# Attention and FFN block on 8 cores: two-part fp32r scores, two heads in the two 64-row halves of TensorE's array, and each step ordered by array mode

## The chip, the cores and the metric

The program runs on the 8 cores of one Trainium2 chip. Each core takes 2 of the 16 batch elements and has all weights; the cores do not talk to each other. The time is the device time in microseconds of the slowest core, and lower is better.

## The reference, cut to what matters

```python
# x: (16, 1024, 256), 16 heads of 16 dimensions
qkv = layernorm(x) @ W_qkv + b_qkv
attn = einsum('bhqd,bhkd->bhqk', q, k) * 0.25        # causal mask, softmax over k
out = einsum('bhqk,bhkd->bhqd', softmax(attn), v)
x = x + layernorm(out @ W_out + b_out)
h = relu(layernorm(x) @ Wq1.T + b1)                  # Wq1, Wq2: weights quantised to -1, 0, 1
x = x + layernorm(h @ Wq2.T + b2)
```

Everything is float32, and a sum over 16 dimensions per score needs more than one bf16 product.

## The kernel before

A core works through its two batch elements in four segments, called opening, first, last and closing. The stages of different elements overlap: while the attention of one element runs, the projections of the next and the FFN of the previous one are put in between. One Python list of items per segment sets the order, and each engine walks the same list and does its own part of each item, so the list is the program order of every engine. The function `trip` makes the list: it has slots, one for each exponential, and a table `PLAN` says in which slot the other items stand.

The heads go in 4 groups of 4. For a group and a chunk `c` of 512 queries there are these items:

- `s` (L1355, with the causal mask L1358): scores with queries on the partitions, which serve only to find each row's maximum. TensorE writes a bank of PSUM from the ring `ring_d` (3 banks, 4 in the opening and in first, where `facc` is the fourth), and VectorE reduces it (L1129). A bank holds one head of 512 or 384 keys, two of 256, or four of 128.
- `split` and `nm`: VectorE splits the maximum in bf16 parts, TensorE transposes them (L1365), VectorE copies them to `nmT` (L1156), and a DMA from SyncE (L861) puts them as further rows under the queries in `qst`.
- `st` (L1321): scores again, with keys on the partitions and the maximum subtracted by those further rows. TensorE writes `ring_a` (3 banks), and ScalarE takes the exponential (L1044) to `probs`. A step has four of these, one for each head, for one tile of 128 keys against 512 queries (fewer on the diagonal).
- `mask`: GpSimd zeroes the upper triangle of a diagonal step (L971).
- `pv` (L1337), two steps behind: probabilities times values for the four heads, in the four 32-column strips of the array, into `acc`.

Precision comes from splitting. `q` and `k` are split in three bf16 parts (HI, MID, LO). Twelve DMAs per group and chunk (`stack_part`, L791) copy six pairs of parts under each other, 6 x 16 = 96 rows, and 3 more rows hold the maximum, so that one matmul of 96 or 99 rows does all six products. HI is made by ScalarE (L1068), the rest by VectorE (`rest`, L1189), MID by ScalarE (L1075), and LO by VectorE or, in first, by GpSimd (the items `ql`, L771). The other products (qkv, output, FFN) use fp32r operands split in two parts; they and the fp32 transposes use the whole array.

In all there are 96 steps: 384 `st` matmuls, of which 192 have 512 columns and 64 each have 384, 256 and 128; 384 `s` matmuls in the same sizes; and 256 mask matmuls of 128 columns.

Of the kernel before, what the change touches and what calls it, by code (L numbers as in the profile page):

```python
# [31 lines left out]
F32 = mybir.dt.float32  # L32
# [7 lines left out]
P = 128  # L40
# [8 lines left out]
ROW_MAX, ROWS = 96, 99  # L49

TWO_MINUS_ONES = float(np.array([0xBF80BF80], np.uint32).view(np.float32)[0])
# [10 lines left out]
QL_LAG = 3  # L62
# [6 lines left out]
HW_STACKS, SPLITS = 7, (0, 0)  # L69
HW_STACKS_1 = 10  # L70
# [14 lines left out]
POOL_QL = ("first",)  # L85
# [8 lines left out]
DR, AR, PT, HB, RB, RQ = {"opening": 4, "first": 4, "last": 3, "closing": 3}, 3, 3, 3, 3, 2  # L94
# [80 lines left out]
def score_units(tiles):  # L175

    units = []
    for i in range(tiles):
        for k0 in range(0, (i + 1) * P, BANK):
            w = min(BANK, (i + 1) * P - k0)  # L180
            n = 1 if w == 3 * P else max(1, BANK // w)
            units += [(i, k0, w, list(range(j, j + n))) for j in range(0, GROUP, n)]
    return units


def trip(name, units, chunks):
# [57 lines left out]
    def scores(g, c, first, last, split, *nm):  # L244
# [4 lines left out]
        for i, u in enumerate(units_of):  # L249
            put(first + (last - first) * i / len(units_of), ("s", g, u))  # L250
        for step in range(3):
            put(split + SPLIT_LAG * step, ("split", g, c, step))
# [3 lines left out]
    def qk(half, *starts):  # L256

        for (c, w), m in zip(((c, w) for c in range(2) for w in range(2)), starts):
            put(m, ("qk", half, c, w))
            put(m + LO_LAG, ("lo", "qk", half, c, w))  # L260
            put(m + QL_LAG, ("ql", half, c, w))
# [30 lines left out]
    for m in range(n_slots):  # L292
        if has_b:
            p, j = divmod(m, GROUP)
            g, s = sequence[p]
            items.append(("st", g, s, j))
            if j == GROUP - 1:
                items.append(("mask", g, s))
                if p >= PV_LAG:
                    items.append(("pv", *sequence[p - PV_LAG]))  # L300
                elif name == "last":
                    items.append(("pv", -1, p - PV_LAG + last_steps))
        elif m < PV_LAG:
            items.append(("pv", -1, m - PV_LAG + last_steps))
        items += slots[m]
# [3 lines left out]
def unit_steps(units):  # L309
# [20 lines left out]
def opening(units, next_units):  # L330

    items = []
    for kind, *key in OPENING:
        if kind == "X":
            items.append((key[0], "X", 1, key[1]))
        elif kind == "s":
            items.append(("s", 4, units[key[0]]))
        elif kind == "s0":
            items.append(("s", 0, next_units[key[0]]))
        elif kind == "split":  # L340
            items += [("split", *key, step) for step in range(3)] if len(key) == 2 else [("split", *key)]
# [8 lines left out]
def transformer_block(nc, x, w_qkv, b_qkv, w_out, b_out, w1, b1, w2, b2, out):  # L350
# [36 lines left out]
    def counted(what, item, name):  # L387
# [19 lines left out]
        if what == "ql":  # L407
            return item if kind == "ql" else None
# [5 lines left out]
    COUNTED = ("d", "d_take", "a_claim", "a", "a_act", "a_dve", "hi", "ql", "ln_x", "ln_c")  # L414
# [61 lines left out]
    with ctx:  # L476
# [12 lines left out]
        ident_bf = sb("ident_bf", [P, P], BF16)  # L489
        mask_bf = sb("mask_bf", [P, P], BF16)  # L490
# [23 lines left out]
        qc = sb("qc", [P, 3, T], BF16)  # L514
        kc = sb("kc", [P, 3, T], BF16)
        rest = sb("rest", [P, RQ, BANK], F32)
# [4 lines left out]
        qst = [sb(f"qst{i}", [ROWS, CH, GROUP, BANK], BF16) for i in range(2)]  # L521
# [976 lines left out]
```

## Time and profile before

| | |
|---|---|
| median of 3 runs | 439.79 us (438.61 to 440.45) |
| profiled execution, span of its slowest core | 438.2 us |
| spans of the 8 cores | 430.8 to 438.2 us |
| busy: PE / DVE / ACT / POOL | 393.0 / 328.6 / 270.0 / 170.8 us |
| mean granted TensorE clock by core | 0.962 to 0.980 |

A profiled execution's own time is its span; the median of the runs is 1.6 us above it. PE is TensorE's matmuls and PEld its weight loads, DVE is VectorE, ACT is ScalarE, POOL is GpSimd, and SPq is SyncE's DMA queue. A matmul's own duration contains the drain of the array, which overlaps the next matmul, so the cost of a matmul in a stream is read from the distance between two starts.

### The profile page before, as it was taken

How to read it: one execution, taken by the hardware profiler on the slowest of the kernel's cores; microseconds unless marked ns; L12 is line 12 of the kernel's file. 1: busy time of each engine (PE TensorE's matmuls, PEld its weight loads, DVE VectorE, ACT ScalarE, POOL GpSimd, SP SyncE). 2: the span in 40 equal slices, each digit the busy share in tenths (PEclk: the TensorE clock that was granted, in tenths of full speed). 3: DMA queues.
4: the chain of work that ended last, by engine and by line, in shares of the span. 5: the costliest groups of instructions: out<-in, count | busy, mean ns of one | idle time of the engine just before them, and what ended most of it. 6: DMA issues, size and time to landing. Idle time of an engine off the chain costs nothing.

```text
span 438.2 us, 10876 instructions; the slowest of 8 cores (430.8 to 438.2 us)
## 1 busy us (share of the span) xinstructions
PE 393.0 (90%) x2947; PEld 235.7 (54%) x2947; DVE 328.6 (75%) x705; ACT 270.0 (62%) x586; POOL 170.8 (39%) x260
## 2 busy tenths in 40 slices
PE   5757889998799999999999989999999999887991
PEld 5745535443245555553465436657666663276991
DVE  2556786889599776888879998878787765657663
ACT  0561026765677677676667776855565767747861
POOL 5543024286665733411214344113444235505242
PEclk9696879999899999999999999999999999999997
DMA  6942310017121102202700021014201000100011
GB/s 179 237 79 74 104 43 2 1 53 165 28 68 46 39 1 64 69 18 62 171 15 3 15 84 51 3 44 127 74 4 50 1 1 2 50 1 1 3 49 48
DMA packets 27112, 23.32 MB, mean 53 GB/s; under 512 B 5760, under 2 KB 26688, under 8 KB 27056
## 3 DMA queue, kind: packets, MB, share of 16 engines
q1 hardware_dynamic: 26704, 22.17, 18.5%
q8 instruction: 28, 0.46, 0.5%
q0 software_dynamic: 352, 0.46, 0.4%
q14 instruction: 28, 0.23, 0.2%
HBM read 7.74 MB, written 2.10 MB: 22 GB/s over the span
## 4 chain that ended last, share of the span: by engine, by line
PE 69%; DVE 8%; issue 6%; DMA 5%; POOL 4%; SPq 3%; ACT 3%; ACTq 0%; DVEq 0%; POOLq 0%
PE acc L1337 13%; PE ring_a L1321 13%; PE ring_d L1355 12%; PE ring_a L1451 5%; PE facc L1466 5%; PE ring_d L1281 5%; PE ring_d L1413 3%; SPq L791 3%; PE ring_d L1358 3%; PE ring_d L1397 2%; DVE pm L1129 2%; PE facc L1355 2%; DVE stats L1251 2%; DMA kst<-kc 2%; POOL rstd L985 1%
## 5 line engine op out<-in xcount | busy, mean ns | idle before, releaser
L1044 ACT ACTIVATE probs<-ring_a 128x512 f32<-128x512 f32 (+3 forms) x384 | 171.3, 494 | 96.9 <-PE ring_a L1321 94.8
L1129 DVE TENSOR_REDUCE pm<-ring_d 128x1 f32<-128x512 f32 (+3 forms) x257 | 159.0, 655 | 24.1 <-PE ring_d L1358 13.3
L1321 PE MATMUL ring_a<-qst,kst 99*128 99x512 bf16 (+3 forms) x384 | 120.8, 335 | 5.5 <-ACT probs L1044 2.5
L1355 PE MATMUL ring_d<-kst,qst 96*128 96x512 bf16 (+3 forms) x331 | 100.6, 335 | 10.4 <-DMA qst<-qc 4.4
L971 POOL TENSOR_SCALAR_AFFINE_SELECT probs<-probs 128x512 f32<-128x512 f32 x64 | 42.2, 661 | 102.5 <-ACT probs L1044 102.3
L1337 PE MATMUL acc<-probs,v 128*17 128x512 f32 (+3 forms) x768 | 80.8, 494 | 0.1
L1321 PEld LDWEIGHTS ring_a<-qst,kst 99*128 99x128 bf16 x384 | 36.2, 99 | 52.0 <-issue 36.2
L1355 PEld LDWEIGHTS ring_d<-kst,qst 96*128 96x128 bf16 x331 | 32.9, 100 | 52.3 <-issue 43.5
L1358 PE MATMUL ring_d<-mask_bf,ident_bf 128*128 128x128 bf16 x226 | 44.8, 225 | 0.0
L1129 DVE TENSOR_REDUCE pm<-facc 128x1 f32<-128x512 f32 (+3 forms) x47 | 30.7, 654 | 5.4 <-PE facc L1358 3.2
L1466 PE MATMUL facc<-w2T,h_hi 128*128 128x256 f32 x128 | 30.5, 319 | 3.5 <-DVE h_lo L685 3.0
L663 ACT ACTIVATE r<-ring_a,b_col 128x256 f32<-128x256 f32 x54 | 22.6, 469 | 17.2 <-PE ring_a L1451 16.8
L982 POOL TENSOR_SCALAR var<-mv 128x2 f32<-128x2 f32 (+1 forms) x20 | 6.7, 333 | 62.3 <-DVE mv L1258 62.2
L685 DVE TENSOR_TENSOR h_lo<-r,h_hi 128x512 fp32r<-128x512 f32 x32 | 24.4, 764 | 5.9 <-ACT h_hi L677 5.9
L1337 PEld LDWEIGHTS acc<-probs,v 128*17 128x17 f32 x768 | 12.9, 95 | 24.1 <-issue 22.7
L1466 PEld LDWEIGHTS facc<-w2T,h_hi 128*128 128x128 f32 x128 | 20.6, 190 | 9.3 <-issue 7.9
L1358 PEld LDWEIGHTS ring_d<-mask_bf,ident_bf 128*128 128x128 bf16 x226 | 22.8, 101 | 5.1 <-issue 0.5
L1466 PE MATMUL facc<-w2T,h_lo 128*128 128x256 f32 x128 | 25.4, 280 | 0.0
L1251 DVE BATCH_NORM_STATS2 stats<-y 128x6 f32<-128x256 f32 x48 | 17.9, 416 | 4.8 <-POOL y L698 3.2
L1466 PEld LDWEIGHTS facc<-w2T,h_lo 128*128 128x128 f32 x128 | 19.6, 188 | 0.0
L985 POOL TENSOR_TENSOR rstd<-var,half_neg 128x2 f32<-128x2 f32 (+1 forms) x22 | 19.4, 882 | 0.1
L1355 PE MATMUL facc<-kst,qst 96*128 96x512 bf16 (+3 forms) x53 | 18.7, 365 | 0.8 <-DVE pm L1129 0.4
(173 smaller groups left out, 622.4 us busy)
## 6 DMA issues: line engine op xcount, KB each, us to landing
qst<-qc SPq DMA_DIRECT2D x93, 64.0 KB, 2.5
kst<-kc SPq DMA_DIRECT2D x92, 64.0 KB, 2.5
xin<-x SPq DMA_DIRECT2D x4, 512.0 KB, 6.0
xin<-x SPq DMA_DIRECT2D x2, 1024.0 KB, 6.5
out<-y SPq DMA_DIRECT2D x3, 512.0 KB, 2.9
y<-L_ffn_W SPq DMA_DIRECT2D x1, 1024.0 KB, 8.4
vst<-L_attn_W_qkv SPq DMA_DIRECT2D x6, 128.0 KB, 5.5
hat_y<-L_ffn_W SPq DMA_DIRECT2D x1, 512.0 KB, 9.3
```

The source lines that it names most:

```text
L663: op = nc.scalar.activation(dst, src, ACT.Relu, bias=bias)
L685: ops.tensor_tensor(h_lo[:, u % HB, :, :], r[:, u % RB, :, :], h_hi[:, u % HB, :, :].bitcast(F32), ALU.subtract).then_inc(h_lo_done, 1)
L971: nc.gpsimd.affine_select(out=diag, in_=diag, compare_op=ALU.is_ge, fill=0.0, base=0, pattern=[[0, GROUP], [1, P]], channel_multiplier=-1) ...
L985: nc.gpsimd.tensor_tensor(rstd[:, e, 0:t], var[:, e, 0:t], half_neg[:, 0:t], ALU.pow).then_inc(ln_sems["rstd"][k], 1)
L1044: nc.scalar.activation(probs[seg.step(g, s) % PT][:, j, off:BANK], bank[:, off:BANK], ACT.Exp, scale=SCALE).then_inc(a_taken, 1)
L1129: nc.vector.tensor_reduce(pm[:, k0 // BANK, i, js[0]:js[-1] + 1], bank[:, 0:w * len(js)].rearrange("p (j w) -> p j w", w=w), AX_X, ALU.max ...
L1251: op = nc.vector.bn_stats(stats[:, e, i, :], src[:, t0 + i, :])
L1321: nc.tensor.matmul(bank[:, off:BANK], kst[g % 2][:, j, P * kt:P * (kt + 1)], qst[g % 2][:, c, j, off:BANK], start=True, stop=True).then_in ...
L1337: mm = nc.tensor.matmul(acc[QUAD * j:QUAD * j + HD + 1, off:BANK], v[:, kt, GROUP * (g % NG) + j, 0:HD + 1], probs[seg.step(g, s) % PT][:, ...
L1355: mm = nc.tensor.matmul(bank[:, n * w:(n + 1) * w], qst[g % 2][0:ROW_MAX, i // CT, j, P * (i % CT):P * (i % CT + 1)], kst[g % 2][0:ROW_MAX ...
L1358: mm = nc.tensor.matmul(bank[:, (n + 1) * w - P:(n + 1) * w], ident_bf[:, :], mask_bf[:, :], start=False, stop=True)
L1466: mm = nc.tensor.matmul(facc[:, D * t:D * (t + 1)], h[:, u % HB, i, P * t:P * (t + 1)], w2T[:, f, :], start=(f == 0 and n == 0 and t == 0) ...
```

## The change

1. `q` and `k` are split in two fp32r parts (HI, LO) in place of three bf16 ones. Three pairs of parts give 48 rows, and 2 rows hold the maximum. The items `ql` are gone on all engines; LO is written directly by what made `rest`.
2. Two heads lie in partitions 0 to 49 and 64 to 113 of `qst` and `kst`. Their matmuls (`st` of heads 0 and 2, then of 1 and 3; `s` with `r` = 0 and 1) stand next to each other, each in one 64-row half of the array and each with a bank of its own. An `s` item now covers one or two heads, so there are 320 reduces, where there were 304.
3. The mask is a product of two bf16 tiles in 64 rows, built by 12 GpSimd instructions in the opening, and the maximum needs two DMAs per group and chunk, where it needed one. The stack stays at twelve DMAs of 64 KB.
4. Within a step `trip` puts first the `st` and `s` items, then `mask` and `pv`, and then all others. `PLAN` stays as it is.

```diff
-HI, MID, LO = range(3)
-PAIRS = ((LO, HI), (MID, MID), (HI, LO), (MID, HI), (HI, HI), (HI, MID))
-STACKS = 2 * len(PAIRS)
+HI, LO = range(2)
+PAIRS = ((LO, HI), (HI, LO), (HI, HI))
+ROW_MAX = 16 * len(PAIRS)
+ROWS = ROW_MAX + 2
+STACKS = 2 * HALVES * len(PAIRS)
...
-    for m in range(n_slots):
-        if has_b:
-            p, j = divmod(m, GROUP)
-            g, s = sequence[p]
-            items.append(("st", g, s, j))
-            if j == GROUP - 1:
-                items.append(("mask", g, s))
...
+    for p in range(n_slots // GROUP):
+        g, s = sequence[p]
+        step = [item for m in range(GROUP * p, GROUP * (p + 1)) for item in slots[m]]
+        in_halves = [item for item in step if item[0] == "s"]
+        carried = [item for item in step if item[0] == "lo" and item[1:] not in step]
+        for n in range(PAIR_HEADS):
+            items += [("st", g, s, j) for j in HEAD_ORDER[HALVES * n:HALVES * (n + 1)]]
+            if n == 0:
+                items += carried
+            k = len(in_halves) // (HALVES * PAIR_HEADS) * HALVES
+            items += in_halves[:k] if n == 0 else in_halves[k:]
+        items.append(("mask", g, s))
+        if p >= PV_LAG:
+            items.append(("pv", *sequence[p - PV_LAG]))
+        elif name == "last":
+            items.append(("pv", -1, p - PV_LAG + last_steps))
+        items += [item for item in step if item not in in_halves and item not in carried]
...
-                        nc.tensor.matmul(bank[:, off:BANK], kst[g % 2][:, j, P * kt:P * (kt + 1)],
-                                         qst[g % 2][:, c, j, off:BANK], start=True, stop=True).then_inc(a_full, 1)
+                            pe.wait_ge(max_stacked, (seg.ib * (NG * CH) + (CH * g + c + 1)) * MAX_DMAS)
+                        r, jp = divmod(j, PAIR_HEADS)
+                        rows = slice(HALF * r, HALF * r + ROWS)
+                        nc.tensor.matmul(bank[:, off:BANK], kst[g % 2][rows, jp, P * kt:P * (kt + 1)],
+                                         qst[g % 2][rows, c, jp, off:BANK], start=True, stop=True).then_inc(a_full, 1)
...
+                        for n, jp in enumerate(js):
+                            for r, bank in enumerate(banks):
+                                rows = slice(HALF * r, HALF * r + ROW_MAX)
+                                mm = nc.tensor.matmul(bank[:, n * w:(n + 1) * w], qst[g % 2][rows, i // CT, jp, P * (i % CT):P * (i % CT + 1)],
+                                                      kst[g % 2][rows, jp, k0:k0 + w], start=True, stop=not diagonal)
```

TensorE's program order in segment first, for one step of 512-column exponentials of group 0, with group 1's maxima (`s`) and a projection (L1413) beside them, before:

```order
L1355 MATMUL facc<-kst1,qst1 128x512
L1358 MATMUL facc<-mask_bf,ident_bf 128x128
L1321 MATMUL ring_a0<-qst0,kst0 128x512
L1321 MATMUL ring_a1<-qst0,kst0 128x512
L1355 MATMUL ring_d0<-kst1,qst1 128x512
L1321 MATMUL ring_a2<-qst0,kst0 128x512
L1355 MATMUL ring_d1<-kst1,qst1 128x512
L1413 MATMUL ring_d2<-xT_hi,wqkv_hi 128x512 x2
L1413 MATMUL ring_d2<-xT_hi,wqkv_lo 128x512 x2
L1413 MATMUL ring_d2<-xT_lo,wqkv_hi 128x512 x2
L1321 MATMUL ring_a0<-qst0,kst0 128x512
L1337 MATMUL acc<-probs1,v 17x512 x4
```

The same place of the changed kernel, where L1330 is `st`, L1373 is `s`, L1346 is `pv` and L1435 is the projection:

```order
L1330 MATMUL ring_a0<-qst0,kst0 128x512
L1330 MATMUL ring_a1<-qst0,kst0 128x512
L1373 MATMUL ring_d1<-kst1,qst1 128x512
L1373 MATMUL ring_d2<-kst1,qst1 128x512
L1330 MATMUL ring_a2<-qst0,kst0 128x512
L1330 MATMUL ring_a0<-qst0,kst0 128x512
L1373 MATMUL facc<-kst1,qst1 128x512
L1373 MATMUL ring_d0<-kst1,qst1 128x512
L1346 MATMUL acc<-probs1,v 17x512 x4
L1435 MATMUL ring_d1<-xT_hi,wqkv_hi 128x512 x2
L1435 MATMUL ring_d1<-xT_hi,wqkv_lo 128x512 x2
L1435 MATMUL ring_d1<-xT_lo,wqkv_hi 128x512 x2
```

The projection moved from between the `st` matmuls to behind `pv`, and the fourth `st`, which takes `ring_a0` again, stands two `s` matmuls and one `st` behind the first one.

The second place is the transpose of group 0's second maximum (`nm`, L1365), early in first, on TensorE, before. Behind these rows come 12 rows of `s` and mask matmuls, and then the first `st` that needs this maximum:

```order
L1364 NO_OP
L1365 MATMUL facc<-ident_bf,nm 48x128
L1413 MATMUL ring_d0<-xT_hi,wqkv_hi 128x512 x2
L1413 MATMUL ring_d0<-xT_hi,wqkv_lo 128x512 x2
L1413 MATMUL ring_d0<-xT_lo,wqkv_hi 128x512 x2
L1321 MATMUL ring_a2<-qst0,kst0 128x128
L1321 MATMUL ring_a0<-qst0,kst0 128x128
L1337 MATMUL acc<-probs1,v 17x384 x4
```

The same place of the changed kernel, where the last row is the first `st` that needs the maximum:

```order
L1346 MATMUL acc<-probs1,v 17x384 x4
L1386 NO_OP
L1387 MATMUL ring_d1<-ident,nm 32x128
L1435 MATMUL ring_d2<-xT_hi,wqkv_hi 128x512 x2
L1435 MATMUL ring_d2<-xT_hi,wqkv_lo 128x512 x2
L1435 MATMUL ring_d2<-xT_lo,wqkv_hi 128x512 x2
L1330 MATMUL ring_a1<-qst0,kst0 128x512
```

The transpose moved behind the step's `pv`, and only one projection of six matmuls is left between it and its user.

## Rows read from the trace of the kernel before

**Rows 1.** The page: span, busy time of two engines, clock in 40 slices

```profile
span 438.2 us, 10876 instructions; the slowest of 8 cores (430.8 to 438.2 us)
...
PE 393.0 (90%) x2947; PEld 235.7 (54%) x2947; DVE 328.6 (75%) x705; ACT 270.0 (62%) x586; POOL 170.8 (39%) x260
...
PEclk9696879999899999999999999999999999999997
```

**Rows 2.** Windows: stretch, its length, busy (instructions) PE, PEld, DVE, ACT, POOL, clock, DMA

```profile
75.00:350.00 275.00, 266.13 (x2026) 146.46 (x2025) 229.63 (x481) 188.85 (x420) 111.24 (x150) 0.99 0.19 50
...
225.00:275.00 50.00, 45.58 (x329) 24.92 (x328) 44.90 (x101) 35.24 (x78) 19.03 (x29) 1.00 0.12 33
```

**Rows 3.** The same window for line L1321 alone, then for L1355: PE and PEld

```profile
75.00:350.00 275.00, 99.48 (x314) 29.88 (x314) 0.99 0.19 50
...
75.00:350.00 275.00, 97.72 (x324) 31.50 (x324) 0.99 0.19 50
```

**Rows 4.** Chain in order of time, 157 to 162 us: start, time until the next piece

```profile
157.13 0.44 PE ring_d L1372 x4
...
158.01 0.22 PE ring_a L1321
158.23 0.98 PE acc L1337 x8
159.21 0.32 PE facc L1355
...
160.97 1.45 PE ring_d L1413 x6
```

**Rows 5.** Timeline of PE at 72 us: start, duration, instruction

```profile
72.46 0.22 PE L1355 MATMUL ring_d<-kst,qst 96*128 96x128 bf16 x1
72.52 0.22 PE L1358 MATMUL ring_d<-mask_bf,ident_bf 128*128 128x128 bf16 x1
...
72.98 0.27 PE L1355 MATMUL ring_d<-kst,qst 96*128 96x256 bf16 x1
73.09 0.22 PE L1358 MATMUL ring_d<-mask_bf,ident_bf 128*128 128x128 bf16 x1
```

**Rows 6.** Groups by line and shape: busy us, mean ns, idle before

```profile
L1129 DVE TENSOR_REDUCE pm<-ring_d 128x1 f32<-128x512 f32 x159 | 103.7, 683 | 13.9 <-PE ring_d L1355 9.2 <-PE ring_d L1358 4.0
...
L1321 PEld LDWEIGHTS ring_a<-qst,kst 99*128 99x128 bf16 x384 | 36.2, 99 | 52.0 <-issue 36.2
...
L1129 DVE TENSOR_REDUCE pm<-ring_d 128x1 f32<-128x384 f32 x54 | 28.0, 551 | 5.6 <-PE ring_d L1358 5.1
...
L1413 PEld LDWEIGHTS ring_d<-xT_hi,wqkv_lo 128*128 128x128 f32 x24 | 4.5, 189 | 1.1
...
L771 DVE TENSOR_TENSOR kc<-rest,kc 128x512 bf16<-128x512 f32 x4 | 4.1, 1029 | 0.6 <-ACT kc L1075 0.5
```

**Rows 7.** Timeline 22 to 33 us, from the first k parts to the first s

```profile
22.67 0.75 DVE L1189 SCALAR_TENSOR_TENSOR rest<-facc,bqk_col,kc 128x512 f32<-128x512 f32 x1 [0.64 <-ACT kc L1068]
...
24.25 0.69 DVE L771 TENSOR_TENSOR kc<-rest,kc 128x512 bf16<-128x512 f32 x1 [0.24 <-ACT kc L1075]
...
32.78 0.26 PE L1355 MATMUL ring_d<-kst,qst 96*128 96x128 bf16 x1 [4.39 <-DMA qst<-qc]
```

**Rows 8.** Timeline of PE: transpose of a maximum and its users

```profile
69.66 0.24 PE L1365 MATMUL facc<-ident_bf,nm 128*48 128x128 bf16 x1
...
73.15 0.38 PE L1321 MATMUL ring_a<-qst,kst 99*128 99x512 bf16 x1
...
110.88 0.71 PE L1321 MATMUL ring_a<-qst,kst 99*128 99x512 bf16 x2 [2.39 <-DMA qst<-nmT]
```

**Rows 9.** Timeline of PE at 366 us, steps with nothing but exponentials

```profile
365.89 0.38 PE L1321 MATMUL ring_a<-qst,kst 99*128 99x512 bf16 x1 [0.41 <-ACT probs L1044]
```

**Rows 10.** Waits of PE in 75 to 350 us: total, times, longest

```profile
PE ring_a L1321 <- DMA qst<-nmT: 2.4, 1, 2.4
PE ring_d L1355 <- DVE pm L1129: 2.0, 4, 1.3
```

More of the change, by code:

```diff
@@ L65 @@
 LO_LAG = 1
-HW_STACKS, SPLITS = 7, (0, 0)
-HW_STACKS_1 = 10
+HW_STACKS, SPLITS = 8, (0, 0)
+HW_STACKS_1 = 12
 VECTOR_NORMS = (
@@ L93 @@
 QUANT_PIECES = 8
-DR, AR, PT, HB, RB, RQ = {"opening": 4, "first": 4, "last": 3, "closing": 3}, 3, 3, 3, 3, 2
+DR, AR, PT, HB, RB = {"opening": 4, "first": 4, "last": 3, "closing": 3}, 3, 3, 3, 3
 PLAN = {
@@ L180, in score_units @@
             w = min(BANK, (i + 1) * P - k0)
-            n = 1 if w == 3 * P else max(1, BANK // w)
-            units += [(i, k0, w, list(range(j, j + n))) for j in range(0, GROUP, n)]
+            n = min(PAIR_HEADS, 1 if w == 3 * P else BANK // w)
+            units += [(i, k0, w, list(range(j, j + n))) for j in range(0, PAIR_HEADS, n)]
     return units
@@ L249, in scores @@
         for i, u in enumerate(units_of):
-            put(first + (last - first) * i / len(units_of), ("s", g, u))
-        for step in range(3):
+            put(first + (last - first) * i / len(units_of), *(("s", g, u, r) for r in range(HALVES)))
+        for step in range(2):
             put(split + SPLIT_LAG * step, ("split", g, c, step))
@@ L291, in trip @@
     items = []
-    for m in range(n_slots):
-        if has_b:
-            p, j = divmod(m, GROUP)
-            g, s = sequence[p]
-            items.append(("st", g, s, j))
-            if j == GROUP - 1:
-                items.append(("mask", g, s))
[L299 to L305, printed above, removed]
+    if not has_b:
+        for m in range(n_slots):
+            if m < PV_LAG:
+                items.append(("pv", -1, m - PV_LAG + last_steps))
+            items += slots[m]
+        return items
+    for p in range(n_slots // GROUP):
[15 more added lines that the diff above has]
+        items += [item for item in step if item not in in_halves and item not in carried]
     return items
@@ L336, in opening @@
         elif kind == "s":
-            items.append(("s", 4, units[key[0]]))
+            items += [("s", 4, units[key[0]], r) for r in range(HALVES)]
         elif kind == "s0":
-            items.append(("s", 0, next_units[key[0]]))
+            items += [("s", 0, next_units[key[0]], r) for r in range(HALVES)]
         elif kind == "split":
-            items += [("split", *key, step) for step in range(3)] if len(key) == 2 else [("split", *key)]
+            items += [("split", *key, step) for step in range(2)]
         elif kind == "warm":
@@ L860, in stack_max @@
                 sp.wait_ge(d_taken, seg.done("d_take", "nm", g, c))
-                sp.dma_start(qst[g % 2][ROW_MAX:ROWS, c, :, :], nmT[:, :]).then_inc(max_stacked, 16)
+                rows = 2 * GROUP * CT // HALVES
+                for r in range(HALVES):
+                    sp.dma_start(qst[g % 2][HALF * r + ROW_MAX:HALF * r + ROWS, c, :, :].bitcast(F32), nmT[rows * r:rows * (r + 1), :].bitcast(F32)).then_inc(max_stacked, 16)
             def store(b, c):
@@ L932, in work @@
                     kind, *key = item
-                    if kind == "ql" and seg.name in POOL_QL:
-                        add_ql(pool, nc.gpsimd, seg, item)
+                    if kind == "masks":
+                        make_masks()
                     elif kind == "bias":
@@ L1340, in work @@
                     elif kind == "s":
-                        g, u = key
+                        g, u, r = key
+                        if r > 0:
+                            continue
+                        banks = [bank]
+                        for other in [("s", g, u, r) for r in range(1, HALVES)]:
+                            banks.append(ring_d[seg.place("d", other, DR[seg.name])])
+                            need(pe, d_taken, seg.free("d", "d_take", other, DR[seg.name]))
                         i, k0, w, js = SU[u]
```

161 lines of the change are left out of this document (76 added, 85 removed), and 10 rows, old and new, of the table OPENING.

## The prediction

> **What bounds the kernel now.** I read the page first: of a span of 438.2 us TensorE (PE) is busy for 393.0 and VectorE (DVE) for 328.6 [rows 1]. An average over stages says little, so windows came next. From 75 to 350 us, the 275 us in which the steps of four exponentials run with projections, maxima and FFN between them, PE is busy for 266.1 us, which is 97%, DVE for 229.6 (83%) and ScalarE for 188.9 (69%) [rows 2]. PE's waits in that stretch name two causes of 2 us or more, 2.4 us on a maximum's DMA and 2.0 us on reduces [rows 10]. The reader is to see that PE sets the pace of those 275 us and that DVE is next, only 37 us of work behind. Ahead of 75 us the kernel starts up at a lower clock [rows 1], and behind 350 us no scores for maxima are left; those two parts change little.
>
> A profiled span of 438.2 stands 1.6 us below the runs' median of 439.8. I sum against the span and add 1.6.
>
> **What the row matmuls cost now.** Distances between starts give the price in a stream at full clock: 0.22 us for 512 columns [rows 4], 0.11 for 256, and 0.06 for 128, of a score or of the mask alike [rows 5]. 384 columns lie between, 0.17. For 384 `st` and 384 `s` matmuls that is 384 x 0.22 + 128 x (0.17 + 0.11 + 0.06) = 128 us, and 256 masks add 15: together 143 us.
>
> **What they cost then.** Three bounds. An fp32r matmul of 512 columns streams in 1.45 / 6 = 0.24 us [rows 4], about a tenth slower than bf16, so 0.18, 0.12 and 0.06 for the narrower ones.
>
> - Two halves overlap fully: 192 x 0.24 + 64 x (0.18 + 0.12 + 0.06) = 69, and 128 mask pairs x 0.06 = 8. Together 77, which saves 66 us.
> - Two halves overlap but their weight loads go one after another. A load of fp32r takes 189 ns where bf16 takes 99 [rows 6], and four fp32 transposes of 128 columns, each with its load, take 0.44 us, 0.11 each [rows 4]. A pair then needs at least 0.22: 192 x 0.24 + 192 x 0.22 + 8 to 15 = 96 to 103, which saves 40 to 47.
> - The halves do not overlap: 384 x 0.24 + 128 x (0.18 + 0.12 + 0.11) + 15 = 160, which costs 17.
>
> No row shows two row halves at work. The nearest is `pv`: its 8 matmuls of 512 columns in four column strips take 0.98 us, where 8 matmuls one after another at 0.22 would take 1.76 [rows 4]. So strips of this array do run side by side, with their loads. I take the middle between the first two bounds, 90 us, a saving of 53.
>
> The Trainium skill (TensorE: Matmul & The Clock Gate, Weight-path perf modes) says that the fast weight load does nothing for fp32 and that a plain load takes its columns at 1.2 GHz, 107 ns for 128. That speaks against this change, since the split moves the scores from bf16 to fp32r. The 0.11 us of the transposes agrees with it; by that rule with loads in series the saving would be the 40 to 47 above.
>
> **Added switches.** Behind `pv` the next matmul's step in the chain is 0.32 us where it is 0.22 elsewhere, so a change between column strips and whole array costs 0.10 [rows 4]. In the program order I count 190 changes of array mode before and 261 in the changed kernel (whole to halves 69, halves to strips 94, strips to whole 68, strips to halves 27, 3 others). The 71 more cost 7 us at the same price, which is an assumption for the halves; below is nothing, above twice that.
>
> **PE and DVE in the 275 us.** 314 + 324 of the 768 row matmuls stand there [rows 3], 83%. PE's work falls by 0.83 x 53 = 44 and rises by 6: 266 - 38 = 228 us. DVE loses there the four `ql` subtractions that stand in segment last, 4.1 us [rows 6], and about 2 us of small steps of `split`. It gains 13 of the 16 further reduces: 512 columns take 683 ns and 384 take 551 [rows 6], so 128 columns are 0.132 and two reduces of 256 cost some 0.15 more than one of 512, 2 us. DVE stays at 226. Both engines then have the same work, and neither can hide the other completely behind rings of 3 and 4 banks. The row for that state is 225 to 275 us, where PE is busy for 45.6 and DVE for 44.9 of 50: each 0.90 or 0.91 [rows 2]. So the stretch takes 228 / 0.905 = 252, a gain of 23.
>
> **Bunching.** The four `st` of a step now stand together ahead of `pv`. The fourth reuses the bank of the first, and between them are one `st` and the `s` matmuls, under a microsecond where the exponential must start and end. Behind the waiting `st` stand the rest of `s`, for which DVE waits, and `pv`. Where steps hold nothing else that wait already shows: 0.41 us [rows 9]. There are 314 / 4 = 79 steps in the stretch. At 0.41 each this would be 32 us; at nothing, if `s` fills the gap or DVE is what is waited for anyway, zero. Most steps carry `s` work, so I take 0.1 each, 8 us.
>
> **The maximum's DMA.** For group 0's second chunk 3.5 us lie between the transpose and its first user, and the user does not wait [rows 8]. In the new order six matmuls of 0.24 lie between them, 1.45 us. Up to 2.0 us become a wait. The one of 2.4 us at 110.9 [rows 8] stays about as it is, with two DMAs in place of one. I add 2 us. Behind that `st` is all of PE's work.
>
> **Opening.** LO of the first keys is now written at 22.67 + 0.75 = 23.42 us, where the copies waited until 24.25 + 0.69 = 24.94 [rows 7]. All that then leads to the first `s` at 32.78, which waited 4.39 us on these DMAs [rows 7], is the same twelve copies, eight on SyncE where it had seven. I take 1 us of the 1.5; GpSimd's 12 mask instructions stand ahead of its four copies, but it only waited there for the keys. The other 130 row matmuls stand ahead of 75 us or behind 350, many at the lower clock, next to reduces that do not get faster: 4 us, between 0 and 10. ScalarE's 16 and GpSimd's 8 removed operations lie on no path.
>
> **Sum.** 438.2 - 23 + 8 + 2 - 1 - 4 = 420, and with the 1.6 about **421.5 us**.
>
> **The rivals.**
>
> - *A, forecast*: halves overlap, DVE takes over half of the gain. 421.5 us; with full overlap and no bunching 409, with loads in series and 0.2 us of bunching 434. Chance 0.60.
> - *B, both engines fill up*: PE is busy for 97% of the stretch today [rows 2]. If that stays, the stretch takes 228 / 0.97 = 235: 40 + 5 - 2 = 43 less, 397 us; with full overlap some 385. For it: today's fill. Against it: the 0.90 of 225 to 275 us and the maxima in bursts. Chance 0.14. The Trainium skill (TensorEngine Tiling (Array Packing), PSUM Bottleneck) says that tiling speeds up TensorE but not the emptying of PSUM, which may then be the bottleneck; that is DVE's 226 us in A.
> - *C, the halves run one after another*: row matmuls cost 160 where they cost 143, and switches 7. PE has nothing to hide behind, so 438.2 + 24 - 2, with the 1.6 about 462 us. It decides against the change from the point at which the row matmuls cost over 143 - 7 = 136 us, 85% of two runs in series. For it: no row shows such a pair in fp32r. Against it: `pv`. Chance 0.12.
> - *D, the bunching at full price*: 0.41 us in each of 79 steps takes 32 us, more than the 23 won. 438.2 - 23 + 32 + 2 - 5, about 446 us; at 0.3 us 437. Chance 0.14.
>
> **How the numbers follow.** A measurement of this kernel tells about 0.5% from no change, 437.6 to 442.0 us. A and B lie below it, and D in its milder third: faster 0.77. The middle of D: same 0.06. C and the rest of D: slower 0.17. The range leaves out the lower half of B and C: 396 to 446 us. A's own range is 409 to 434.
>
> **What would show each step.** The chain should have two `st` (L1330) starting within some 0.02 us and the next pair 0.24 later for 512 columns; 0.2 and more for 128 columns would mean loads in series. Windows of the middle should show DVE at 88% or more and PE below 93%. Waits of PE on reduces (L1142) should be the largest, those of `st` on ScalarE some 8 us in total, and one on `qst<-nmT` near 65 us should appear. I am wrong if pairs start 0.24 apart (C), if PE waits over 25 us on exponentials (D), or if the clock, 0.99 over the stretch today [rows 2], falls to its lower level in the middle because PE stands still more often.

## The result and the profile after

The changed kernel takes 563.5 us (median of 4 runs, 560.5 to 567.4) where the kernel before takes 440.1 (4 runs on the same chip): a ratio of 1.282, 95% interval 1.276 to 1.288. It is slower by 123 us, where the prediction said 421.5 us and a range up to 446. The profiled execution has a span of 565.8 us on its slowest core.

Page of the changed kernel: span, busy times, clock in 40 slices, as in [rows 1]:

```profile
span 565.8 us, 11000 instructions; the slowest of 8 cores (546.2 to 565.8 us)
...
PE 471.5 (83%) x2947; PEld 287.5 (51%) x2947; DVE 316.1 (56%) x681; ACT 258.2 (46%) x570; POOL 161.5 (29%) x262
...
PEclk9866785975989997896679656879566999759998
```

VectorE and ScalarE do a little less than before, as the diff says. TensorE, which was to be relieved of 46 us, is busy for 78 us more, and stands still for 94 us, where it was 45. The digits 5 to 7 in the clock's row now go through the whole kernel. They are spells at the lower of its two levels (1.2 GHz); summed over a core's clock records they last 174 to 224 us, where they lasted 17 to 33 us.

Windows of the changed kernel, 75 to 350 us (stretch, length, busy and instructions of PE, PEld, DVE, ACT, POOL, clock, DMA share, GB/s), to be held against [rows 2]; below it the same for a short stretch that the text comes back to:

```profile
75.00:350.00 275.00, 242.61 (x1477) 130.81 (x1476) 167.09 (x351) 137.06 (x308) 79.25 (x105) 0.79 0.15 38
```

```profile
66.90:71.00 4.10, 3.68 (x15) 1.97 (x16) 4.10 (x8) 1.24 (x3) 0.00 (x0) 0.50 0.01 2
```

In the 275 us TensorE got through 2026 matmuls before and gets through 1477 now. DVE, which the prediction saw filled up at 226 us of 252, is busy for 61% of the stretch. No engine is full: the kernel waits for its own order, and its matmuls run at a mean clock of 0.79.

Waits of PE over the whole span (line, releaser: total, times, longest):

```profile
PE ring_a L1330 <- ACT probs L1062: 23.6, 52, 1.5
PE ring_d L1373 <- DVE pm L1142: 16.6, 25, 1.5
PE ring_d L1373 <- DMA kst<-kc: 10.0, 2, 9.5
...
PE ring_a L1330 <- ACT r L675: 4.3, 8, 0.8
...
PE ring_a L1330 <- DMA qst<-nmT: 2.5, 3, 1.9
```

The 9.5 us are the first `s` of the opening, for which the kernel before waited 4.39 us [rows 7]. [rows 10] is for 75 to 350 us. In that stretch the wait for reduces grew from 2.0 to 5.5 us, and the one for exponentials like this, before and in the changed kernel:

```profile
PE ring_a L1321 <- ACT probs L1044: 0.4, 1, 0.4
```

```profile
PE ring_a L1330 <- ACT probs L1062: 14.8, 33, 1.5
```

The chain at 195 us (start, time until the next piece, what), in the kind of step that [rows 4] shows:

```profile
195.32 0.39 ACT kc L1086
195.72 0.07 issue
195.78 0.02 ACTq L480
195.80 0.11 issue
195.91 0.69 ACT w1T L1047
196.60 0.14 issue
196.73 0.47 PE ring_a L1330
197.20 0.02 issue
197.22 0.47 PE ring_a L1330
197.69 0.26 PE ring_d L1373 x2
197.95 0.98 PE acc L1346 x8
198.93 0.58 PE ring_a L1319 x4
199.51 1.41 PE ring_d L1435 x6
```

This is the cost of the moved items in one picture. Behind `pv` stand the transposes of a weight (L1319, which take a bank of `ring_a`) and a projection (L1435). ScalarE must empty both (`kc`, `w1T`) before the next step's second pair of `st` gets its bank. TensorE has no row matmul to put in between, since they all stand in one place.

The same place on the timeline (start, duration, instruction, idle time and releaser in brackets) shows a second cost, which the waits above count only in part. PEld is the weight load of a matmul:

```profile
195.59 0.50 PE L1330 MATMUL ring_a<-qst,kst 50*128 50x512 f32 x2
...
196.48 2.06 ACT L1062 ACTIVATE probs<-ring_a 128x512 f32<-128x512 f32 x4
...
196.73 0.95 PE L1330 MATMUL ring_a<-qst,kst 50*128 50x512 f32 x2 [0.40 <-ACT w1T L1047]
...
197.19 0.18 PEld L1330 LDWEIGHTS ring_a<-qst,kst 50*128 50x128 f32 x1 [0.30 <-issue]
```

The step's first pair of `st` starts together and is done in 0.50 us. The second pair takes 0.95: its first matmul takes the only free bank of `ring_a`, and its other one starts 0.47 us later, when ScalarE has taken an exponential out of the next bank. `ring_a` has three banks and a pair needs two at once. On core 0 this happens in 90 of the 96 steps: the two matmuls of the second pair start more than 0.1 us apart (of the first pairs 6 do), and in 89 of the 90 the late one starts some 0.145 us behind the end of an exponential. In sum 62 us lie between the two starts. Only 25 of them are named as waits, since TensorE counts as busy while the first matmul drains. So nearly half of the `st` pairs hardly run side by side.

### The profile page after: what moved, and what is told of

Read it like the earlier page. It is cut to its first block, busy times and chain, and to the rows that moved or that the text cites. A ratio compares the mean times of both kernels' runs of the same rounds, so it can differ in the third digit from the quotient of the medians.

```text
span 565.8 us, 11000 instructions; the slowest of 8 cores (546.2 to 565.8 us)
## 1 busy us (share of the span) xinstructions
PE 471.5 (83%) x2947; PEld 287.5 (51%) x2947; DVE 316.1 (56%) x681; ACT 258.2 (46%) x570; POOL 161.5 (29%) x262
## 4 chain that ended last, share of the span: by engine, by line
PE 64%; DVE 9%; issue 9%; ACT 8%; DMA 3%; SPq 3%; POOL 2%; DVEq 0%; ACTq 0%; POOLq 0%
PE acc L1346 16%; PE ring_a L1330 14%; PE ring_d L1373 8%; PE ring_a L1473 5%; PE facc L1488 5%; PE ring_d L1288 5%; ACT probs L1062 4%; DVE pm L1142 4%; PE ring_d L1435 3%; DMA kst<-kc 1%; PE ring_d L1379 1%; PE ring_d L1394 1%; PE ring_d L1419 1%; DMA bo_row<-L_attn_b_out 1%; DVE stats L1258 1%
## 5 line engine op out<-in xcount | busy, mean ns | idle before, releaser
L1062 ACT ACTIVATE probs<-ring_a 128x512 f32<-128x512 f32 (+3 forms) x384 | 163.4, 494 | 152.8 <-PE ring_a L1330 151.3
L1330 PE MATMUL ring_a<-qst,kst 50*128 50x512 f32 (+3 forms) x384 | 128.6, 489 | 34.3 <-ACT probs L1062 23.6
L1330 PEld LDWEIGHTS ring_a<-qst,kst 50*128 50x128 f32 x384 | 61.4, 220 | 101.9 <-issue 98.0
L1373 PE MATMUL ring_d<-kst,qst 48*128 48x512 f32 (+3 forms) x324 | 88.2, 469 | 29.8 <-DVE pm L1142 16.6
L1346 PE MATMUL acc<-probs,v 128*17 128x512 f32 (+3 forms) x768 | 102.9, 616 | 1.6 <-ACT oT L1092 1.6
L1373 PEld LDWEIGHTS ring_d<-kst,qst 48*128 48x128 f32 x324 | 46.1, 225 | 43.7 <-issue 42.0
L1379 PE MATMUL ring_d<-mask_k,mask_q 64*128 64x128 bf16 x216 | 35.7, 268 | 0.0
L1373 PE MATMUL facc<-kst,qst 48*128 48x512 f32 (+3 forms) x60 | 26.6, 463 | 1.6 <-DVE pm L1142 1.2
L1346 PEld LDWEIGHTS acc<-probs,v 128*17 128x17 f32 x768 | 13.6, 100 | 19.3 <-issue 15.0
L1379 PEld LDWEIGHTS ring_d<-mask_k,mask_q 64*128 64x128 bf16 x216 | 16.9, 114 | 12.6 <-issue 10.0
L687 POOL CAST h_hi<-r 128x512 fp32r<-128x512 f32 x16 | 9.8, 611 | 35.7 <-ACT r L675 30.4
```

Source lines behind the costliest of these rows:

```text
L1062: nc.scalar.activation(probs[seg.step(g, s) % PT][:, j, off:BANK], bank[:, off:BANK], ACT.Exp, scale=SCALE).then_inc(a_taken, 1)
L1330: nc.tensor.matmul(bank[:, off:BANK], kst[g % 2][rows, jp, P * kt:P * (kt + 1)], qst[g % 2][rows, c, jp, off:BANK], start=True, stop=True) ...
L1346: mm = nc.tensor.matmul(acc[QUAD * j:QUAD * j + HD + 1, off:BANK], v[:, kt, GROUP * (g % NG) + j, 0:HD + 1], probs[seg.step(g, s) % PT][:, ...
L1373: mm = nc.tensor.matmul(bank[:, n * w:(n + 1) * w], qst[g % 2][rows, i // CT, jp, P * (i % CT):P * (i % CT + 1)], kst[g % 2][rows, jp, k0: ...
L1379: mm = nc.tensor.matmul(bank[:, (n + 1) * w - P:(n + 1) * w], mask_q[half, :], mask_k[half, :], start=False, stop=True)
```

## The experiments

They form a grid, operand kind and array mode against order, with tests of single costs beside it. Each was timed in 3 rounds, with the kernel before on the same chip, unless said otherwise.

### The new order alone

```diff
+        for n in range(2):
+            items += [("st", g, s, j) for j in (2 * n, 2 * n + 1)]
+            if n == 0:
+                items += carried
+            items += scores_of[:k] if n == 0 else scores_of[k:]
+        items.append(("mask", g, s))
...
+        items += [item for item in step if item not in scores_of and item not in carried]
```

This goes into the kernel before: bf16 in three parts, whole array.

> The kernel before with the new order of a step alone (four exponentials' scores and the maxima's scores first, then pv, then the rest); bf16 operands and the whole array stay. Theory C (clock): the halves' matmuls leave TensorE with too little work between its waits, its granted clock falls to 1.2 GHz for much of the run, and that is the loss; then the order alone leaves the clock at 0.93 or more and the time within 4% of before, 440 to 457 us. Theory W (waits): the bunched order makes TensorE wait for ScalarE and VectorE, and the clock only follows; then this kernel alone takes 480 us or more.

It took 501.1 us, ratio 1.140 (1.132 to 1.148), with the clock at 0.96 to 0.98. The order alone costs 61 us, and not through the clock.

### The halves in the old order

The changed kernel with `st` pairs in the slots of the first and third exponential and all else in its old slot.

> The changed kernel with the old order of slots: projections, FFN and maxima between the two pairs of exponentials' scores again. Theory C: the clock stays at 0.80 to 0.90 and the time at 500 to 560 us. Theory W: waits on ScalarE and VectorE fall from 40 us to under 15, the clock is 0.93 or more and the time 420 to 450 us.

It took 499.5 us, ratio 1.140 (1.133 to 1.147), with the clock at 0.86 to 0.91 and 89 to 139 us per core at the lower level. So the change without its order costs 60 us. That is not the row halves alone, but the two-part fp32r operands, the halves and `st` in pairs together. The order alone cost 61 and all together 123: the two nearly add up (`st` in pairs is in both), so each of them had to be taken apart.

### Which part of the order: st in pairs, or the other items behind pv

First, in the kernel before, only the pairs of `st` (all others in their slots):

> The kernel before, with one thing changed in its order: the four st of a step stand in two pairs (ahead of the slots' other items of the first and of the third exponential). Everything else stays in its slot, bf16 in three parts, whole array. Theory R (the order costs its 61 us because st matmuls stand together and wait for ring_a's three banks): half of the bunching should bring a good part of it, 460 to 480 us, with waits of st on the exponentials near 20 us. Theory M (the order costs because the other items of a step are moved in one block behind pv, so that ScalarE and VectorE get their exponentials and reduces in bursts): within 5 us of before, 438 to 446 us.

It took 446.9 us, ratio 1.017 (1.009 to 1.026): 7 us, between 4 and 11. Then the opposite, `st` and `s` in their slots and the rest behind `pv`:

```diff
+        for j in range(GROUP):
+            items.append(("st", g, s, j))
...
+            items += [item for item in slots[GROUP * p + j] if item[0] == "s"]
...
+        items += [item for item in step if item[0] != "s" and item not in carried]
```

> The kernel before, with the other part of the order alone: the four st stay evenly spaced with the s items of their slots between them, and all that is neither st nor s is moved behind the step's pv. Theory M: most of the 61 us, 480 to 500 us, since 2 to 5 us of TensorE's work without any exponential or reduce in it then stand in one block. Theory R: within 10 us of before, 438 to 450 us. The clock should stay above 0.95 in both.

It took 485.0 us, ratio 1.102 (1.093 to 1.112): 45 us, and with the 7 us of the pairs most of the 61. Its timeline of PE (start, duration, instruction, idle time and releaser in brackets):

```profile
238.45 0.63 PE L1405 MATMUL ring_d<-ident,att 128*128 128x128 f32 x4 [1.13 <-DVE att L1174]
238.91 0.33 PE L1329 MATMUL ring_a<-qst,kst 99*128 99x128 bf16 x3
240.09 0.22 PE L1329 MATMUL ring_a<-qst,kst 99*128 99x128 bf16 x1 [0.84 <-ACT probs L1052]
...
242.98 0.38 PE L1329 MATMUL ring_a<-qst,kst 99*128 99x512 bf16 x1 [0.68 <-ACT probs L1052]
243.29 0.62 PE L1345 MATMUL acc<-probs,v 128*17 128x256 f32 x8
243.84 0.51 PE L1289 MATMUL ring_d<-wo_hi,aT_hi 128*128 128x256 f32 x2
```

A step waits for its exponentials while it has nothing else, and then does the output projection (L1289) in one block, in which ScalarE gets no exponential. Before, the one stood between the other. A third order tells whether the length of the block matters: the rest in two blocks, behind the second `st` and behind `pv`.

> The kernel before with st and s in their slots, as in the experiment with one block behind pv (485.0 us), but the other items of a step in two blocks: those of the first two slots stand behind the second st, those of the last two behind pv (split, nm, the emptying and the transposes of acc stay behind pv). If it is the length of the block without exponentials and reduces that costs, half the length should bring back most of the 45 us: 446 to 460 us. If it is that these items come later than PLAN puts them (each then up to a step late for its users), the time stays near 475 us or more, since half of them are still late.

It took 469.8 us, ratio 1.073 (1.068 to 1.078). The half length brings back 15 of the 45 us, less than the first theory wanted and more than the second. So both play a part, and how much of the remaining 31 us is lateness of single items (the transposes for `split`, `ot`, a LayerNorm) is open.

### The array mode alone

The kernel with halves in the old order, in which each row matmul takes both heads' rows at once. Items, DMAs, reduces and operand kind stay. `s` and the mask are changed in the same way.

```diff
-                        rows = slice(HALF * r, HALF * r + ROWS)
+                        rows = slice(0, HALF + ROWS)
```

> The kernel of the experiment with halves in the old order (499.5 us), in which each score matmul and each mask matmul now takes both row halves at once (112 to 128 rows, whole array): it computes sums over two heads and so no attention, but it keeps the fp32r parts, the items, the DMAs, the reduces and the order. Pairs no longer overlap and there are 190 mode switches in place of 345. Theory C (in the halves the granted clock falls because a half counts as less activity): the clock is 0.95 or more, and the time 450 to 470 us, faster than with halves, though its score matmuls cost 160 us where pairs cost 90. Rival (fp32r operands, the order in pairs or the DMAs cost the 60 us, whatever the array mode): 495 us or more with the clock up. If the halves' overlap is worth its 70 us: over 530 us.

It took 494.3 us, ratio 1.125 (1.118 to 1.132), with the clock at 0.95 to 0.96. The clock rose as expected, the time hardly moved: 5 us, as the rival had it. So of the 60 us in the old order the halves are 5, and 47 are there without them, against bf16 with the same `st` pairs (494.3 against 446.9). The same in the new order:

> The changed kernel with each score and mask matmul taken over both row halves at once (it computes sums over two heads, no attention): the new order, fp32r in two parts, whole array, 190 mode changes. From whole array in the old order (494 us) and the order's price with bf16 (54 us over st in pairs alone): 494 + 54 = 548 us, less than the 563 us with halves, with a clock of 0.93 or more against 0.80 to 0.84. Rival: the halves still save what they save in a dense stream, and the whole array takes over 600 us; or the whole array hides part of the order's waits, 520 us.

It took 531.5 us, ratio 1.203 (1.196 to 1.209): less than the 548 expected, and 32 us faster than the changed kernel, though every pair of score matmuls is done one after another. Two groups by shape of core 0 of the changed kernel and then of core 0 of this one (line, operation, shapes, count | busy us, mean ns of one | idle before):

```profile
L1330 PE MATMUL ring_a<-qst,kst 50*128 50x512 f32 x192 | 73.5, 541 | 17.1 <-ACT probs L1062 12.5 <-DMA qst<-nmT 2.0 <-ACT r L675 1.1
...
L1346 PE MATMUL acc<-probs,v 128*17 128x512 f32 x384 | 64.8, 753 | 1.6 <-ACT oT L1092 1.6
```

```profile
L1331 PE MATMUL ring_a<-qst,kst 114*128 114x512 f32 x192 | 70.1, 434 | 11.3 <-ACT probs L1063 6.9 <-DMA qst<-nmT 2.3 <-ACT r L675 1.3
...
L1347 PE MATMUL acc<-probs,v 128*17 128x512 f32 x384 | 51.4, 607 | 1.7 <-ACT oT L1093 1.7
```

`pv` is the same work in both, and these matmuls take 64.8 us against 51.4. The clock is what differs: at its upper level a `pv` matmul takes 0.097 us to the next start in both kernels, at its lower level 0.18, and 245 of the 768 stand at the lower level with halves, 8 with the whole array (core 0 of each). The 192 `st` of 512 columns take 73.5 us in halves and 70.1 one by one.

To close the account I added up, from the timeline of one core of each kernel, the distances between starts of neighbouring groups of matmuls without the idle time named there (us; "unchanged" are `pv` and all whole-array work):

| | unchanged | s and mask | st | idle |
|---|---|---|---|---|
| before | 233 | 87 | 75 | 33 |
| whole array, old order | 226 | 108 | 98 | 51 |
| halves, old order | 256 | 75 | 89 | 61 |
| whole array, new order | 225 | 109 | 105 | 76 |
| halves, new order (the change) | 275 | 81 | 106 | 83 |

In the new order the halves win 28 us on `s` and mask and nothing on `st`, and lose 50 us on work that they don't touch. In the old order they win 42 and lose 30.

Why nothing on `st`, the pairs of a step show, on core 0 and at the full clock: the first pair takes 0.33 us to the next start with halves and 0.47 with the whole array, a gain of 0.14. The second, torn pair takes 0.69 without its named wait, and 0.62 with the whole array. That is 13 us won over 96 steps and some 5 lost again, and the lower clock, which 49 of the 192 pairs meet, takes some 9 more.

### What the clock has to do with it

The first test is a kernel of matmul stretches alone, with 30 whole-array ones ahead of each (one profiled run).

> No attention at all: a row of stretches of matmuls on random data, each after 30 whole-array matmuls; the output is zeros. Dense pairs in two halves of 50 rows with 512 and with 128 columns, one half alone, 99 rows of fp32r, 64-row bf16 pairs, column strips, a mix that switches modes, and four stretches paced by ScalarE at one 512-column copy per tick. If halves by themselves count too little, the dense pairs run at 1.2 GHz (0.45 us a pair); if only waiting lowers the clock, dense pairs stay at 2.4 GHz (0.24 us a pair) and the paced ones fall. Pairs of 128 columns: 0.06 us if loads overlap, 0.22 us if they go one after another.

Three windows of its core 7 (columns as in the windows of 75 to 350 us above): 90 pairs of 512 columns, 90 matmuls of 512 columns in one half alone, 90 pairs of 128 columns.

```profile
15.40:36.00 20.60, 20.60 (x182) 18.43 (x182) 0.00 (x0) 0.00 (x0) 0.00 (x0) 1.00 0.01 2
42.60:78.30 35.70, 35.70 (x91) 27.02 (x90) 0.00 (x0) 0.00 (x0) 0.00 (x0) 0.55 0.00 0
114.40:130.80 16.40, 16.40 (x181) 16.28 (x180) 0.00 (x0) 0.00 (x0) 0.00 (x0) 0.60 0.00 1
```

A pair of 512 columns costs 0.229 us and keeps the clock at 1.00. One half alone is never idle, and yet the clock goes to its lower level (0.55 over the stretch); so it does for pairs of 128 columns (0.60), while whole-array fp32r matmuls of 128 columns, 0.114 us apart for 10.2 us, stay at 1.00. So a busy share of 1 did not keep the clock up in the two stretches in halves. In the same kernel, two pairs for each tick of 0.72 us of ScalarE ran at 0.88, and two whole-array matmuls per tick at 1.00; with one pair or one whole-array matmul per tick both fell, to 0.54 and 0.58.

The first matmuls of the third stretch, while the clock was still up (a timeline row):

```profile
114.36 2.23 PE L62 MATMUL bank<-a,w 50*128 50x128 f32 x36
```

That is 18 pairs in about 2 us, 0.11 a pair: the loads of the two halves overlap, since two fp32 matmuls of 128 columns with their loads took 0.22 in [rows 4]. The Trainium skill (TensorE: Matmul & The Clock Gate, The mechanism) says that a weight load overlaps with a running matmul only when the row group differs. For different row groups the trace agrees. For the "only" it does not: in the same kernel 90 matmuls of 99 rows and 512 columns, all in the same rows and each with its load, stand 0.231 us apart, so these loads are hidden too, and the measurement decides. The fear of loads in series, 40 to 47 us of saving, is refuted.

The second test puts work into the changed kernel to raise the clock: 12 matmuls of 64 columns ahead of each `pv` that add zeros.

```diff
+                        for _ in range(FILL):
+                            nc.tensor.matmul(acc[:, BANK - P // 2:BANK], warm_bf, zero_bf[:, :], start=False, stop=False, skip_group_check=True)
```

> The changed kernel with 12 more whole-array matmuls of 64 columns ahead of each of the 96 pv, which add zeros: pure further work, some 0.5 us a step at full clock, 45 to 50 us in all. Theory C: the clock rises to 0.88 or more, and despite the further work the time does not rise above 563 us; 510 to 560 us. Theory W: the work comes on top, 600 us or more, with the clock at 0.80 to 0.84.

It took 581.9 us, ratio 1.330 (1.321 to 1.339), 18 us more than the changed kernel, between the two theories. The clock rose to 0.88 to 0.91, and the time at the lower level fell from 197 to 122 us in the mean of the cores. From start to start the fillers take 46 to 48 us, and they add 96 changes of array mode, 7 us by the next section. So of some 54 us only 18 are left in the time, and about 36 came back, near 0.5 us for each of the 75 us less at the lower level. More than that can hardly come back, as the lower level is half of the upper one. That is not enough to pay for them.

### A change of array mode

In the kernel with `st` in pairs (446.9 us), a probe of 64 rows ahead of each pair, and as its control the same with 128 rows. Half-array probes add 355 changes of mode.

```diff
+                        if j % 2 == 0:
+                            nc.tensor.matmul(bank[:, BANK - 64:BANK], ident_bf[0:P // 2, :], ident_bf[0:P // 2, 0:64], start=True, stop=True)
```

> The kernel before with st in pairs (446.9 us), and ahead of each of the 192 pairs one matmul more, of 64 rows and 64 columns in bf16 on the identity, which writes a bank that the following st overwrites. It stands in one row half, so 355 changes of array mode are added (545 in place of 190). If a change costs the 0.17 us of the mixed stream: 60 us more than the same kernel with whole-array probes, about 510 to 515 us. At the 0.10 us that the prediction took: 36 us more, 490. If changes are hidden behind the drains: the same time as with whole-array probes.

> The control: the same 192 probes with 128 rows, whole array, no mode change added. Each costs some 0.03 to 0.06 us of TensorE: 6 to 12 us over 446.9, so 453 to 459 us.

These took 475.4 and 448.2 us, ratios 1.078 (1.075 to 1.082) and 1.017 (1.014 to 1.020), with the clock above 0.95 in both. The difference is 27.2 us, or 0.077 us for each change, less than both prices expected. The 0.17 us of the expectation comes from the kernel of stretches, in which a round of two pairs, eight strips and three whole-array matmuls takes 2.54 us, 0.53 more than the same matmuls in dense streams, for three changes. The 192 whole-array probes themselves cost next to nothing (1.017 with them, 1.017 without).

### The masks in the opening

The kernel with halves in the old order, with the 12 mask instructions behind GpSimd's first stacking DMAs.

> The kernel with halves in the old order, with the twelve mask instructions of GpSimd moved behind its first four stacking DMAs, which they held up in the opening. If they are on the path to the first s, as the trace of the changed kernel reads: 3 to 5 us less than 499.5, 495 us, and the first s starts near 32 us where it started near 36. If the last DMA's 6 us is set by the traffic and not by its late start: within 1 us of 499.5.

It took 498.0 us, ratio 1.129 (1.119 to 1.139), which is not told apart from 499.5. The first `s` starts at 34.3 us over the mean of the 8 cores, and at 33.4 with the masks later (31.9 in the kernel before). That is 0.9 us, and the cores of one run differ by 3.7 and 5.7 us: the masks account for little of the loss, if for any.

## Why the prediction was wrong

**What failed.** Three steps of like size, of which the first was no term of the sum at all. In the table, TensorE's account grows from 428 to 545 us: 50 us more idle, 42 more on unchanged work, and 25 more on row matmuls, where the sum had 53 less.

1. *The moved items.* The step "Bunching" priced only the `st` that stand together (8 us). The projections, transposes and FFN items behind `pv` were priced at nothing, though the 97% of [rows 2] was read in steps where they stood between the exponentials. In the kernel before they cost 45 us alone and 61 with the rest of the order. The 1.45 us of a projection [rows 4] were in view, in which no exponential and no reduce is fed, and were not laid beside the waits that they make.
2. *The clock.* It stood in the last sentence, as something that would make the prediction wrong, without a price or a chance. In the changed kernel it takes 42 to 50 us from work that the change doesn't touch (233 to 275 us against before, 225 to 275 against the whole array), and by the same split into upper and lower level some 25 us from the row matmuls.
3. *The row matmuls at 90 us.* In the table they take 187 us, where they took 162. The halves run side by side as foretold, but the price of a pair was too low, and nearly half of the `st` pairs are torn apart by a ring of three banks, a wait that the sum had at 0.1 us a step ("Bunching") and that measures 0.65.

These prices depend on what else is changed. Against bf16 with `st` in pairs (446.9 us), the two-part operands in whole-array form cost 47 us in the old order, and moving the items then 37 more, where it costs 54 in bf16; the halves cost 5 us in the old order and 32 in the new one.

**Step by step.**

- *PE sets the pace and DVE is next.* Right for the kernel before. For the changed one "both engines then have the same work" failed: DVE is at 167 of 275 us and PE's work is not the 228 us of the sum. Rival B fell with it. The limit that the Trainium skill (TensorEngine Tiling (Array Packing), PSUM Bottleneck) names was looked for on VectorE, which is busy for 61% of the stretch with all its work. The trace shows it at another place: the second `st` pair of a step waits for ScalarE to empty a bank of `ring_a`, in 90 of 96 steps.
- *Row matmuls, 90 us.* The mechanism was right and the size off. The halves do run side by side with their loads, 0.229 us for 512 columns and 0.11 for 128 in a dense stream, which is the "77 us" bound. In the kernel a pair stands alone between other things, though. On core 3, at a clock of 1.00 over these 6 us:

```profile
234.96 0.28 PE L1387 MATMUL facc<-ident,nm 128*32 128x128 f32 x1
235.17 0.49 PE L1330 MATMUL ring_a<-qst,kst 50*128 50x512 f32 x2
235.50 0.40 PE L1373 MATMUL ring_d<-kst,qst 48*128 48x512 f32 x2
235.75 0.40 PE L1330 MATMUL ring_a<-qst,kst 50*128 50x512 f32 x1
```

  The pair of `st` takes 0.33 us to the next start and the pair of `s` behind it 0.25. Medians over that core at the upper level of the clock are 0.34, 0.28, 0.22 and 0.16 us for a step's first `st` pair of 512, 384, 256 and 128 columns ahead of an `s`; 0.31, 0.25, 0.20 and 0.14 for an `s` pair ahead of its mask, and 0.24 for one of 512 columns ahead of an `st`; and 0.04 for a mask pair. An estimate from these prices, with 96, 32, 32 and 32 pairs of `st` and as many of `s`, is 54 + 45 + 5 = 104 us, not 90. To this come the 62 - 25 = 37 us between the two matmuls of torn pairs that no wait names, some 25 us of lower clock, and 19 us by which the table has the row matmuls of the kernel before above the sum's 143 as well (short waits, and the start of `pv`). Together 185, where the table has 187.
- *Switches, 7 us.* 0.10 was taken, 0.077 measured: 71 of them are 5 us. Right.
- *Bunching of st, 8 us.* 7 us measured with whole-array matmuls in the kernel before, but that does not carry over to pairs in halves. There PE's named waits for exponentials are 23.6 us, less than the 25 us that were to mean rival D. But the time between the matmuls of torn pairs, most of which counts as busy, is about 60 us in the new order, and 29 in the old one, where 47 of 96 second pairs are torn (core 0).
- *The maximum's DMA, 2 us.* 2.5 us in three waits over the whole span, where one of 2.4 was there already [rows 10]. It did not grow as told.
- *Opening, -1 us.* Wrong in sign and small: +3 us over the mean of the cores, since the stacking DMAs ended later although LO was done earlier. The masks account for 1 us of it at most.
- *Rivals.* C is refuted: the halves don't run one after another. D had the right mechanism for the late `st`, the bank of the first one, which is now in 90 of 96 steps; the rest of the order's cost lay beside it, and with the clock the time went far over 446 us.
- *The sums.* By its own terms the forecast is 420.2 + 1.6 = 421.8 us. A's bounds of 409 and 434 us do not follow from its terms: full overlap gives 402, or 412 if VectorE's 226 us are the limit, and loads in series with 0.2 us of bunching give 435 to 442.

The kernel with two-part fp32r operands has a price of its own that the sum used only for the halves: in whole-array form and the old order it takes 47 us more than bf16 with the same `st` pairs (494.3 against 446.9), where rival C's figures say 17 us. In the table its row matmuls are 206 us against 162, and its idle time 51 against 33; the 16 further reduces and the second DMA of the maximum are in these runs too and were not taken apart. So the split in two parts loses against bf16 in three unless the halves pay it back, and under this clock they don't.

**What stays open.** Why an fp32r row matmul takes 0.08 us more behind another kind of matmul (last section), and how much of the idle time that the moved items make is lateness of single items. No run had a fourth bank in `ring_a`, so what the torn pairs cost in the end is not shown, only where the time lies. Nor was a version found that beats the kernel before; the best with halves is the one in the old order, 498 to 500 us.

## What to carry to other kernels

Price every item that an edit moves, not only those that it is about: a list that feeds several engines is tuned by what stands between the matmuls, and a sort by array mode took 45 us by making blocks in which one engine starves. Where an edit puts TensorE's work in half of the array in place of the whole, give the granted clock a price and a chance in the forecast: the unchanged matmuls pay it too. Take a pair's price from where it stands, between other modes and shapes, not from a dense stream. And count the banks that a pair needs at once: where one bank too few is free, the pair runs one after the other, and the profile shows a busy engine.

## What the hardware showed that was not expected

- TensorE without a pause, in 50 rows and 512 columns, ran at a clock of 0.55; the same matmuls in pairs on both halves ran at 1.00.
- VectorE was busy for all 4.10 us of the stretch from 66.9 us, with PE at the lower clock of 0.50 next to it, so there the lower clock cost little. Over the whole kernel the test with fillers gave near 0.5 us for each us at the lower level, about all that half of the clock can take.
- An fp32r row matmul in whole-array form has two prices, at the upper level of the clock. Behind another row matmul one of 512 columns takes 0.235 us to the next start; behind a mask matmul it takes 0.315 and behind `pv` 0.335 (medians of core 7 in the old order). For 384 and 256 columns it is 0.18 and 0.12 against 0.26 and 0.20. The bf16 ones of the kernel before take 0.22 behind a row or a mask matmul and 0.226 behind `pv` (512 columns). No change of array mode lies between mask and row matmul here. The mean of a pair behind `pv`, 0.225 for 384 columns, is what the sum had at 0.18. In the timeline of that kernel, two of 384 columns behind `pv` take 0.45 us, and two of 512 behind them 0.47:

```profile
232.55 0.62 PE L1326 MATMUL ring_a<-qst,kst 114*128 114x384 f32 x2
233.00 0.63 PE L1369 MATMUL ring_d<-kst,qst 112*128 112x512 f32 x2
233.47 0.67 PE L1326 MATMUL ring_a<-qst,kst 114*128 114x384 f32 x2
```

  In the new order, on core 0, two of 512 columns behind a mask matmul take 0.55:

```profile
225.97 0.22 PE L1380 MATMUL ring_d<-mask_k,mask_q 128*128 128x128 bf16 x1
226.00 0.71 PE L1331 MATMUL ring_a<-qst,kst 114*128 114x512 f32 x2
226.55 0.63 PE L1374 MATMUL ring_d<-kst,qst 112*128 112x512 f32 x2
```
